# Causal attention scores: Q's high part times K's low part over 128 rows, with Q padded with zeros, instead of over 64

**Trace summary.** How to read it: one execution, slowest core, us unless ns; L and a number is a source line. 1 busy time by engine, 2 the same in 40 slices (tenths; PEclk the granted TensorE clock), 3 DMA queues, 4 the chain that set the end, 5 groups by cost and what they waited for, 6 DMA issues and landing times.

```text
span 1567.6 us, 36982 instructions
## 1 busy us (share of the span) xinstructions
PE 1274.9 (81%) x11794; PEld 864.5 (55%) x11795; DVE 1008.9 (64%) x2452; ACT 768.0 (49%) x1959; POOL 464.3 (30%) x560
## 2 busy tenths in 40 slices
PE   7857989989999898999989624999946999966675
PEld 6633655646556465565656523777734666633333
DVE  5885767757677576776767670111116888858887
ACT  2415757757577575776768341333313333342222
POOL 3143606236062361715400053000032323302111
PEclk9867999989999899999999756999978999966655
DMA  7312110201102011020200455111030000000000
GB/s 230 100 39 52 33 38 2 56 16 31 40 2 56 16 37 34 2 56 14 56 5 2 120 189 189 34 33 33 30 98 11 0 0 0 1 0 11 13 13 17
DMA packets 61682, 66.98 MB, mean 43 GB/s; under 512 B 32514, under 2 KB 51331, under 8 KB 61411
## 3 DMA queue, kind: packets, MB, share of 16 engines
q1 hardware_dynamic: 58900, 57.96, 13.5%
q0 software_dynamic: 2640, 7.21, 1.4%
HBM read 38.15 MB, written 10.22 MB: 31 GB/s over the span
## 4 chain that ended last, share of the span: by engine, by line
PE 46%; issue 23%; DVE 13%; ACT 7%; POOL 4%; DVEq 3%; DMA 2%; SPq 2%; ACTq 0%; POOLq 0%
PE banks L1558 8%; PE banks L1542 5%; PE banks L1541 4%; PE banks L1571 4%; PE banks L1504 4%; PE banks L1629 3%; ACT P L828 2%; PE banks L1513 2%; PE banks L1752 2%; PE banks L1545 2%; ACT PT_hi L836 2%; DVE AT_lo L1314 1%; POOL sorted_x L664 1%; ACT AT_hi L940 1%; PE banks L1472 1%
## 5 line engine op out<-in xcount | busy, mean ns | idle before, releaser
L1128 DVE TENSOR_TENSOR PT_lo<-banks,PT_hi 128x384 f16<-128x384 f32 (+3 forms) x384 | 201.2, 552 | 165.2 <-ACT PT_hi L836 165.2
L1558 PE MATMUL banks<-cst,P 128*128 128x128 f32 x1152 | 181.0, 285 | 47.4 <-ACT P L828 30.5
L836 ACT ACTIVATE PT_hi<-banks 128x384 f16<-128x384 f32 (+3 forms) x384 | 173.7, 488 | 73.5 <-PE banks L1558 69.9
L1118 DVE TENSOR_REDUCE neg_max<-banks 128x1 f32<-128x256 f32 (+7 forms) x256 | 189.8, 741 | 21.5 <-PE banks L1545 21.0
L828 ACT ACTIVATE P<-banks,neg_max 128x256 f32<-128x256 f32 (+7 forms) x256 | 190.6, 745 | 0.7 <-DVE neg_max L1118 0.5
L1558 PEld LDWEIGHTS banks<-cst,P 128*128 128x128 f32 x1152 | 130.5, 143 | 81.5 <-ACT P L828 30.3
L1541 PE MATMUL banks<-K,Q 128*128 128x512 f16 (+3 forms) x384 | 130.6, 340 | 16.7 <-DMA K<-hi 16.7
L1542 PE MATMUL banks<-lo_k,Q 64*128 64x512 f16 (+3 forms) x384 | 130.9, 341 | 0.0
L1571 PE MATMUL banks<-V_hi,PT_hi 128*128 128x64 f16 x1152 | 116.3, 194 | 9.2 <-ACT z L847 9.2
L847 ACT ACTIVATE z<-banks,inv_sum 128x64 f32<-128x64 f32 x256 | 80.4, 314 | 82.8 <-DVE inv_sum L1141 58.2
L1571 PE MATMUL banks<-V_lo,PT_hi 128*128 128x64 f16 x1152 | 116.0, 194 | 0.0
(11 more groups left out here) (248 smaller groups left out, 3050.9 us busy)
## 6 DMA issues: line engine op xcount, KB each, us to landing
W<-in_L_ffn_W SPq DMA_DIRECT2D x16, 1024.0 KB, 10.6
x_in<-in_x SPq DMA_DIRECT2D x16, 512.0 KB, 3.5
K<-hi SPq DMA_DIRECT2D x32, 256.0 KB, 4.9
Q<-hi SPq DMA_DIRECT2D x16, 256.0 KB, 4.0
Q<-lo_q SPq DMA_DIRECT2D x16, 256.0 KB, 4.3
sorted_x<-zeros POOLq DMA_DIRECT2D x23, 128.0 KB, 3.7
xs<-sorted_x SPq DMA_DIRECT2D x23, 128.0 KB, 2.1
sorted_y<-ys SPq DMA_DIRECT2D x23, 128.0 KB, 1.7
```

What stands on the lines that cost most here:

```text
L836: nc.scalar.activation(PT_hi[:, f % 4, 0:(e - a) * 128], bank(4 + f % 2)[:, 0:(e - a) * 128], ACT.Copy).then_inc(PT_hi_ready, 1)
L1118: nc.vector.tensor_reduce(neg_max[:, g % 4:g % 4 + 1], bank(2 * (g % 2), 2)[:, 0:w], AX.X, ALU.max, negate=True).then_inc(max_ready, 1)
L1128: nc.vector.tensor_tensor(PT_lo[:, f % 4, 0:(e - a) * 128], bank(4 + f % 2)[:, 0:(e - a) * 128], PT_hi[:, f % 4, 0:(e - a) * 128], ALU.sub ...
L1558: last = nc.tensor.transpose(bank(4 + f % 2)[:, (j - a) * 128:(j - a + 1) * 128], P[:, g % 2, j * 128:(j + 1) * 128], const("ident"))
```

**Timings so far.**

| what | value |
|---|---|
| time, median of 3 runs | 1569.81 us (1567.85 to 1573.38) |
| profiled execution | 1569.46 us, span 1567.6 us, mean granted clock 0.883 |
| TensorE matmuls / weight loads, busy | 1274.9 us (81%) / 864.5 us (55%) |
| VectorE / ScalarE / GpSimd, busy | 1008.9 / 768.0 / 464.3 us |
| 128-row score product (L1541) | 384 matmuls, 130.6 us busy; 16.7 us idle before one, for K<-hi |
| 64-row score product (L1542) | 384 matmuls, 130.9 us busy, from 125.4 to 862.9 us |
| weight loads of L1542 | 384, 35.7 us busy, 93.8 us idle before them |
| GpSimd memset of zeros, 128x256 f32 | 0.30 us; 45.46 us idle before the first permutation of weights |
| Q<-hi and K<-hi transfers | 256 KB each, 4.0 and 4.9 us from issue to landing |

**Task.**

```python
def _layernorm(x): ...                      # over the last axis
def _apply_rotary(x, sin, cos): ...         # x * cos + rotate_half(x) * sin

def _L0_attn_ref(x, W_Q, b_Q, W_K, b_K, W_V, b_V, W_O, b_O):   # 16 heads of 64
    q = jnp.einsum('bsd,hdk->bshk', x, W_Q) + b_Q
    k = jnp.einsum('bsd,hdk->bshk', x, W_K) + b_K
    v = jnp.einsum('bsd,hdk->bshk', x, W_V) + b_V
    q, k = _apply_rotary(q, sin, cos), _apply_rotary(k, sin, cos)
    scores = jnp.einsum('bqhd,bkhd->bhqk', q, k) / 8.0
    scores = jnp.where(causal, scores, -jnp.inf)
    z = jnp.einsum('bhqk,bkhd->bqhd', softmax(scores), v)
    return jnp.einsum('bqhd,hdm->bqm', z, W_O) + b_O

# x: (2, 1024, 256, 4), float32
h = _L0_tok_ref(x, conv_w, conv_b, read)            # causal conv of 4 taps, weighted sum over the 4
h = h + _L0_attn_ref(_layernorm(h), ...)            # the stage of the change
h = h + _L0_ffn_ref(_layernorm(h), ...)             # 8 experts, top 1, 256 -> 1024 -> 256
h = h + _L1_attn_ref(_layernorm(h), ...)            # linear attention, 16 heads of 16
h = h + _L1_ffn_ref(_layernorm(h), ...)             # two gated top-32 branches
return h
```

**Change tried.** A new buffer Qz (16 KB per partition) is zeroed once by GpSimd at the start. Per pair and head one more DMA of 64 partitions x 2,048 f16 copies Q's high part to the head's own rows of Qz; the other 64 rows stay zero. The second score product takes all 128 rows of Qz and of lo_k, whose other rows hold the other head. Waits on the transfers count ten per pair instead of eight.

```diff
--- before.py
+++ after.py
@@ -137,6 +137,7 @@
             lo_k = sb("lo_k", [128, 2, N], f16, st)
             Q2 = sb("Q2", [128, 2, 2, N], f16, st)
             K2 = sb("K2", [128, 2, 2, N], f16, st)
+            Qz = sb("Qz", [128, 2, 2, N], f16, st)
             V_hi = sb("V_hi", [128, 2, TILES, 128], f16, st)
             V_lo = sb("V_lo", [128, 2, TILES, 128], f16, st)
             neg_max = sb("neg_max", [128, 4], stack=st)
@@ -282,6 +283,7 @@
         qk_rotated = sem("qk_rotated")
         qk_hi_ready = sem("qk_hi_ready")
         qk_lo_ready = sem("qk_lo_ready")
+        qz_zeroed = sem("qz_zeroed")
         operands_stacked = [sem(f"operands_stacked{k}") for k in range(2)]
         scores_ready = sem("scores_ready")
         max_ready = sem("max_ready")
@@ -499,6 +501,7 @@
                 for h in range(2):
                     own, other = slice(64 * h, 64 * h + 64), slice(64 - 64 * h, 128 - 64 * h)
                     sp.dma_start(Q2[own, par, h, :], hi[own, 0, :]).then_inc(operands_stacked[par], 16)
+                    sp.dma_start(Qz[own, par, h, :], hi[own, 0, :]).then_inc(operands_stacked[par], 16)
                     sp.dma_start(Q2[other, par, h, :], lo_q[own, :]).then_inc(operands_stacked[par], 16)
                     sp.dma_start(K2[own, par, h, :], hi[own, 1, :]).then_inc(operands_stacked[par], 16)
                     sp.dma_start(K2[other, par, h, :], hi[own, 1, :]).then_inc(operands_stacked[par], 16)
@@ -590,6 +593,7 @@
             nc.gpsimd.tensor_scalar(mask16[:], const("causal_add"), 1.0, 0.0, ALU.mult, ALU.add).then_inc(fp16_consts_ready, 1)
 
             nc.gpsimd.memset(zeros[:], 0.0).then_inc(zeros_ready, 1)
+            nc.gpsimd.memset(Qz[:], 0.0).then_inc(qz_zeroed, 1)
             pool.wait_ge(zeros_ready, 1)
             for s in range(SLOT_TILES):
                 pool.dma_start(sorted_x[s * 128:(s + 1) * 128, :], zeros[:]).then_inc(zeros_stored, 16)
@@ -650,7 +654,7 @@
             def pair(hp, par, last):
                 if not last:
                     permute(hp + 1)
-                    pool.wait_ge(operands_stacked[par], 64 * (hp - par) + 128)
+                    pool.wait_ge(operands_stacked[par], 80 * (hp - par) + 160)
                     rotate(hp + 1, 1 - par)
 
             over_pairs(pool, pair)
@@ -1529,9 +1533,10 @@
             def scores(hp, par, g):
                 b, qt, h = STEPS[g]
                 q0, w = b * T + qt * 128, (qt + 1) * 128
-                own = slice(64 * h, 64 * h + 64)
                 if g == 0:
-                    pe.wait_ge(operands_stacked[par], 64 * (hp - par) + 128)
+                    pe.wait_ge(operands_stacked[par], 80 * (hp - par) + 160)
+                    if par == 0 and not (isinstance(hp, int) and hp > 0):
+                        pe.wait_ge(qz_zeroed, 1)
                     pe.wait_ge(qk_lo_ready, NQK * hp + NQK + 1)
                 if g >= 2:
                     pe.wait_ge(probs_ready, NS * hp + g - 1)
@@ -1539,7 +1544,7 @@
                     e = min(a + 512, w)
                     dst = bank(2 * (g % 2), 2)[:, a:e]
                     nc.tensor.matmul(dst, Q2[:, par, h, q0:q0 + 128], K2[:, par, h, b * T + a:b * T + e], start=True, stop=False)
-                    last = nc.tensor.matmul(dst, Q2[own, par, h, q0:q0 + 128], lo_k[own, par, b * T + a:b * T + e],
+                    last = nc.tensor.matmul(dst, Qz[:, par, h, q0:q0 + 128], lo_k[:, par, b * T + a:b * T + e],
                                             start=False, stop=True)
                     if e == w:
                         last = nc.tensor.matmul(bank(2 * (g % 2), 2)[:, w - 128:w], ident16[:], mask16[:], start=False, stop=True,
```

**Outcome.** The kernel now needs 1.5% less time.

The changed kernel takes 1546.55 us (median of 4, 1543.06 to 1550.76) against 1571.39 us of the kernel before beside it: a ratio of 0.9846 with an interval of 0.9814 to 0.9877. That is 25 us less, where 59 us less were forecast.

The account below looks back on a forecast made before the run. The prediction took TensorE, nearly always busy, to bound the attention stage. From 1570 us it took off 62 us of saved TensorE time and added 3 us for transfers: 1511 us, range 1493 to 1535.

Parts of the forecast that it names:

- The stall: Attention's 64-row score products: row-count changes keep weight loads from running ahead; removing both edges saves 77 us of TensorE time.
- The shared accumulation bank: Score products in attention: possible other reason the weight loads wait; then nothing is saved and it takes 1574 us.
- Four fifths arrive: Attention stage: of 77 us TensorE time saved, four fifths, 62 us, shorten the kernel; ScalarE and VectorE come close behind.
- The steps without projection work and the last pair of heads: Attention stage: places where ScalarE and VectorE most closely follow TensorE, so part of its saving is lost; no separate size.
- Two more transfers per pair, 3 us: Two more 256 KB transfers per pair: only the first pair waits, a quarter more data there, about 3 us.
- Zeroing in GpSimd's idle time: Zeroing Qz on GpSimd: some 9 us, in a stretch where GpSimd idles 45 us before its next work.
- The way to be slower: Score products' weight loads wait for something other than row count; nothing saved, transfers remain, 1574 us; chance of slower 0.03.

**Why the prediction was wrong.**

**Main cause.** Only part of the freed TensorE time lay on the path, because TensorE and ScalarE take turns there. The forecast was 59 us less (1511 us, 1493 to 1535); it came to 25 us less (1546.6 us). The score products after the change free 74.6 us of TensorE in the attention loop, and the loop gets 30.9 us shorter; the other 43.7 us became idle time of TensorE, most of it waits for ScalarE's exponentials (30.5 us before, 66.4 us after). TensorE was at the lower of its two clock levels (1.2 GHz) for 48.5 us of the loop before and 27.4 us after, which may have a part in the 30.9 us. Cut at its mask products, one per step, the loop has 255 stretches, of which 226 ran at 2.4 GHz in both kernels; there 22.4 us of 62.4 us freed arrive.

With 128 rows in the even steps alone (the pair's first head) the loop won 26.7 us, 20.9 us of it in such stretches; with 128 rows in the odd steps alone it won 6.4 us, none of it there, though each frees about half. In an odd step the score products run behind a projection unit, beside ScalarE's row of copy, copy and exponential, which takes 2.00 us from the start of the first copy to the next transposes both before and after, in the steps read. In an even step they stand ahead of the projection unit, on the path. Halving ScalarE's copy of the projection in the changed kernel, 0.214 us less in 56 places, shortened its loop by 11.5 us: that copy is on the path. Some 11 of the 32 us that the even steps free at 2.4 GHz don't come through either; where they go was not traced.

**The stall: right.** The step that a change between 64 and 128 rows keeps weight loads from running ahead, at 384 products x 2 edges x 0.10 us = 77 us, held: products of 512 columns start 0.22 us apart instead of 0.31, and TensorE's busy time fell by 77.8 us, 74.6 us of it in the attention loop. That the sum came out so near is in part luck, as the clock helped: at 2.4 GHz in both kernels it is 62.4 us for 354 of the 384 products, 0.09 us per edge. With 64 rows put back, and the weights still taken from the new buffer, the waits of the 64-row product's loads were 86.7 us again (87.0 before, none after). The shared accumulation bank is not the cause either: the two products still share it after the change. The Trainium skill, "TensorE: Matmul & The Clock Gate", section "The mechanism", says that a weight load is pulled ahead of running matmuls when its row group doesn't conflict with theirs or when it goes to the background weight buffer, and further down that it overlaps with them only when its row group differs. The second sentence does not hold in this trace: loads over the same 128 rows start 0.22 us ahead of their own matmul, under the one before, while those between 64 and 128 rows wait for its end; the measurement decides.

**Four fifths arrive: wrong, and the step that cost most.** This term, the share of TensorE's saving that reaches the end, was set at 62 us of 77 and measured 30.9 us of 74.6, or 41% (36% where the clock was at 2.4 GHz in both kernels). It was taken from TensorE's busy share (38 of 40 us), with ScalarE and VectorE at about 30 of 40. A busy share of 75% doesn't show whether an engine is in the chain: here ScalarE waits for TensorE in one half of two steps and TensorE for ScalarE in the other. The trace before had the sign of it, a wait of 0.36 us for the exponential right behind the odd step's scores: what is saved ahead of such a wait is lost in it. The steps without projection work and the last pair of heads were rightly named as places of loss: the last pair got 0.6 us shorter (68.9 to 68.2 us) with 7.4 us freed. But the odd steps elsewhere, which were not named, gave nearly nothing as well.

**Two more transfers per pair, 3 us: right in size.** From GpSimd's first work on the weights to the first mask product it is 58.7 us before and 60.9 us after, 2.2 us more; later pairs don't wait for them. The cost was priced as a quarter more data, and what grew was the issuing: SyncE took 8.0 us to issue eight transfers and 10.6 us to issue ten, while from the last issue to the first score product it is 3.9 us in both kernels.

**Zeroing in GpSimd's idle time: wrong.** It was priced by GpSimd alone, where it had room (some 9 us expected and 6.92 us taken, of 45 us). But it held up VectorE: the cast of the convolution's taps took 6.52 us instead of 0.69, and ended 0.5 us after the memset. The convolution's first matmul came 1.7 us later, the stores of zeros 6.5 us later, and one read of x kept TensorE waiting 3.54 us, where before no read after the first cost over 0.63 us; that the stores held up this read is not shown. In all GpSimd's first work on the weights started 6.3 us later (67.0 to 73.3 us); with the zeroing moved to the idle first 7 us of the kernel it started at 65.4 us, and the cast took 0.69 us. The size varies: in four other variants with the zeroing beside the cast this work started at 71.2 to 74.6 us. With the transfers, the attention loop began 8.5 us late where 3 us were forecast. The loop's 30.9 us less these 8.5 us, and 0.7 us from the rest of the kernel, are the 23.1 us between the two profiled spans.

**The way to be slower** (the loads wait for something else than the row count, 1574 us) did not happen; with the stall left in and the transfers paid, the kernel took 1577.0 us against 1568.7 us before.

**What to carry to other kernels.**

Where two engines take turns, put each saving between the waits: time freed ahead of a wait for another engine only lengthens that wait, and a wait of a few tenths of a us in the trace before is already a sign of it, whatever the busy shares say. Products over 64 and over 128 rows in turn cost TensorE 0.09 to 0.10 us at each change here, and zero rows remove it: products of 512 columns over 128 rows start 0.22 us apart whether half of their rows are zero or not. Before filling an engine's idle time, look at what the other engines do in that stretch.

**What was not expected of the hardware.**

A GpSimd memset of 128 x 8192 f16 (6.92 us) held up a VectorE cast from SBUF to SBUF until its end, 6.52 us instead of 0.69, while a VectorE tensor_tensor that started 0.43 us before the memset took its 1.30 us in both kernels. The Trainium skill, "SBUF — State Buffer", section "Who interferes with whom", says that a cast in a two-port mode and a GpSimd instruction contend for a shared pair of ports, which whoever starts first keeps for the whole instruction; tensor_tensor has no such mode and, with two inputs from SBUF, contends with a GpSimd instruction that reads SBUF, not with one that only writes it. This trace agrees: the cast, started 0.94 us after the memset, ends 0.54 us after it.
